# A decoder on eight cores: filler passes of two stages as eight float32 tiles, read once by VectorE

## The chip, the cores and the metric

One Trainium2 chip, all eight cores, one launch. Each core takes four of the 32 batches (four "slots") and holds a copy of every weight. The metric is the device time in microseconds of the slowest core. Engines are called TensorE (PE; its weight loads are PEld), VectorE (DVE), ScalarE (ACT), GpSimd (POOL) and SyncE (SP).

## The reference

Two decoder layers with norms behind each residual, on `x` of 32 x 100 x 256 and a context of 32 x 1444 x 64:

```python
x = _layernorm(x + _L0_attn_ref(x, ...))              # phi(q) * cumsum(phi(k) * v)
x = _layernorm(x + _L0_xattn_ref(x, ctx_512, ...))    # causal softmax, 16 heads of 16
x = _layernorm(x + _L0_ffn_ref(x, W1, W2))            # rounded to a grid of 0.1, gelu
x = _layernorm(x + _L1_attn_ref(x, ...))              # 32 heads of 8, rotary, int8-like rounding
x = _layernorm(x + _L1_xattn_ref(x, ctx_512, ...))    # 16 heads over all 1444 keys
x = _layernorm(x + _L1_ffn_ref(x, ...))               # silu-gated
```

What the change adds is in none of these lines: its products go into PSUM banks that nothing of the result reads.

## The kernel before

Every engine runs its own program in one block, and semaphores order them. The first four sublayers are the "front": a list of stages (`FRONT`, line 65) that all engines walk in the order of `front_order()`, which yields pairs of a stage and a slot. Slots 0 and 1 go ahead, slots 2 and 3 follow one group of stages later. An engine does its part of a stage in `front(j, stage)`; where it has none, nothing is issued. The last sublayers are a second list, `ITEMS`, walked afterwards.

Around the change the order of the pairs is: `x0_pause` of slots 0 and 1; the last round of the first cross attention of 0 and 1; turn and values of round 3 of slots 2 and 3; `oT1` of 0 and 1; `x0_pause` of 2 and 3; the last round of 2 and 3; `out_x0` of 0 and 1; `oT1` of 2 and 3; `ln2` of 0 and 1; `out_x0` of 2 and 3; `xT2` of 0 and 1; `ln2` of 2 and 3; `hid_a` of 0 and 1; `hid_b` of 0 and 1.

In them, TensorE does: scores, turns (transposes, line 733) and values of the attention; `oT1`, two transposes of the attention's result (`flip`, line 675); `out_x0`, the projection; `xT2`, two transposes of the normed rows; `hid_a` and `hid_b`, the two halves of the first feed-forward product. `x0_pause` has no work of its own. VectorE has no part in `oT1`; in `out_x0` it adds the residual and takes the statistics (lines 1256, 1243, 1246), in `ln2` it normalises (line 1251), in `hid_a` and `hid_b` it rounds (line 1347). GpSimd takes the root between the statistics and `ln2` (line 1550). ScalarE copies what TensorE turned.

Behind some stages TensorE issues filler passes, whose results are not read (line 642):

```python
def fill(n):
    for _ in range(2 * n):
        mm(psum[:, ACC, 0:2 * P], ident_b[:], filler)
```

The table `FILL` (line 393) gives their number by stage; `x0_pause` and `oT1` have 1 each, so two passes of 256 bfloat16 columns behind each slot. All matmuls go through `mm` (line 635). PSUM has 8 banks: the front's slots use 0, 5, 6 and 7, bank 2 is the fillers', banks 1, 3 and 4 are used later. `hid` holds one tile of 128 x 800 float32 for each slot; it is first written in `hid_a`. `ones` is a 128 x 128 float32 tile of ones, `HPB` is 4, `T` is 100, `LAT` is 64. Ahead of `hid_b` of slot 0 (`ROUND_AT`), TensorE adds up the weights' magnitudes into bank 3.

Of the kernel before, what the change touches and what calls it, by code (L numbers as in the profile page):

```python
# [25 lines left out]
ALU = mybir.AluOpType  # L26
ACT = mybir.ActivationFunctionType
AX = mybir.AxisListType
# [4 lines left out]
SLOTS = 4  # L33
# [5 lines left out]
LAT = 64  # L39
# [14 lines left out]
HPB = 4  # L54
# [39 lines left out]
def front_order():  # L94

    taken = 0
    for g in range(len(GROUPS)):
        for stage in GROUPS[g]:
            for j in range(HALF):
                yield stage, j  # L100
        while taken < g + 1 - lag_of(g):
            for stage in GROUPS[taken]:
                for j in range(HALF, SLOTS):
                    yield stage, j
            taken += 1
# [45 lines left out]
def decoder_kernel(nc, a):  # L151
    B, T, _ = a["x"].shape
# [4 lines left out]
    with ExitStack() as ctx:  # L157
        def sb(name, shape, dt=F32):
            return ctx.enter_context(nc.sbuf_tensor(name, shape, dt))
# [3 lines left out]
        def sem(name):  # L163
            if name not in sems:
                sems[name] = ctx.enter_context(nc.semaphore(name))
            return sems[name]
# [6 lines left out]
        ones = sb("ones", [P, P])  # L173
# [37 lines left out]
        def per_slot(name, shape, dt=F32):  # L211
            return [sb(f"{name}{j}", shape, dt) for j in range(SLOTS)]
# [26 lines left out]
        hid = per_slot("hid", [P, FC, T])  # L239
# [21 lines left out]
        normed = attn  # L261
# [20 lines left out]
        drec = sb("drec", [P, HU])  # L282
# [36 lines left out]
        psum = ctx.enter_context(nc.psum_tensor("psum", [P, 8, 512], F32))  # L319
# [66 lines left out]
        def need_round(eng, name, j, r, R):  # L386
# [3 lines left out]

        FILL = {"x0_pause": 1, "oT1": 1, "ln3": 1, "normed": 2, "quant_x": 3, "quant_xT": 1, "qkv1": 1, "rope": 2, "low1": 3,
                "qT1": 1, "kT1": 1, "kT1_pause": 4, ("a1", 0, "scores"): 2, ("a1", 0, "turn"): 2, ("a1", 1, "scores"): 2,
                "quant_o": 3, "out_a1": 2}
        FILL_TURN, FILL_QUERY, FILL_MAX, FILL_ROW, FILL_CHUNK = 4, 2, 1, 4, 4
# [3 lines left out]
        def early_bank(n):  # L400
            return psum[:, EARLY_BANKS[n % len(EARLY_BANKS)], :]
# [231 lines left out]
        def _(pe):  # L633
            def mm(out, lhsT, rhs, start=True, stop=True):
                return nc.tensor.matmul(out, lhsT, rhs, start=start, stop=stop)  # L635
# [6 lines left out]
            def fill(n):  # L642
                for _ in range(2 * n):
                    mm(psum[:, ACC, 0:2 * P], ident_b[:], filler)

            def prepare_head(n):

                h, third = divmod(n, 3)
                i = h % 2
                at = h % 2 * LAT  # L650
                if third == 0:
                    pe.wait_ge(sem(f"head_weights{i}"), 16 * 3 * (h // 2 + 1))
                    if h >= 1:
                        pe.wait_ge(sem("head_high"), h)
                    for c in range(2):
                        last = mm(psum[0:QH, 1, c * LAT:(c + 1) * LAT], qrT_h[i][:, c * QH:(c + 1) * QH], krT_h[i])
                    last.then_inc(sem("qrkr"), 1)
                elif third == 1:
                    if h >= 1:
                        pe.wait_ge(sem("head_stored"), h)  # L660
                    mm(psum[at:at + LAT, 3, 0:D], kckv_h[i], woT_h[i])
                    pe.wait_ge(sem("qrkr_sb"), h + 1)
                    for c in range(2):
                        last = mm(psum[0:KX, 1, 2 * LAT:3 * LAT], kcqT_h[i][:, c, :], qrkr[i][:, c, :], c == 0, c == 1)
                    last.then_inc(sem("cqk"), 1)
                else:
                    pe.wait_ge(sem("cqk_sb"), h + 1)
                    for c in range(DC):
                        last = mm(psum[:, 3, D + c * LAT:D + (c + 1) * LAT], wq_h[i][:, c * P:(c + 1) * P], cqk[i])
                    last.then_inc(sem("head_weights_used"), 1)  # L670
# [179 lines left out]
            def early_keys(k):  # L850

                need(pe, "keys_rotated", 0)
                if k >= len(EARLY_BANKS):
                    pe.wait_ge(sem("early_low"), k - len(EARLY_BANKS) + 1)
                turn_keys(early_bank(k), 0, k).then_inc(sem("early_keys"), 1)
# [43 lines left out]
            def walk(items):  # L899
                for item in items:  # L900
# [7 lines left out]
                    if what == "row" and i == 0:  # L908
                        pe.wait_ge(sem("head_stored"), HX)
                        fill(FILL_ROW)  # L910
                    if what == "chunk" and i == 0:
                        fill(FILL_CHUNK)
                    if what == "front":
                        front(i, k)
                        fill(FILL.get(k, 0))
                    elif what == "out_begin":
                        project_heads(take(("out", i, 0)), i, 0, EARLY_HEADS)
# [91 lines left out]
            for stage, j in front_order():  # L1009
                if (stage, j) == (ROUND_AT, 0):  # L1010
                    pe.wait_ge(sem("wabs"), 1)
                    mm(psum[:, 3, 0:2], ones[:], wstat[:, 0:2]).then_inc(sem("wabs_sum"), 1)
                front(j, stage)
                fill(FILL.get(stage, 0))
                if (stage, j) in PREPARE:
                    prepare_head(PREPARE[stage, j])
                if (stage, j) in EARLY_KEYS:
                    early_keys(EARLY_KEYS[stage, j])
# [191 lines left out]
        def _(dve):  # L1210
            V = nc.vector
# [8 lines left out]
            def round_weights():  # L1220

                dve.wait_ge(sem("wabs_sum"), 1)
                V.tensor_scalar(wstat[:, 2:3], psum[:, 3, 0:1], 1.0 / (D * NQKV), EPS, ALU.mult, ALU.max)
                V.tensor_scalar(wstat[:, 3:4], psum[:, 3, 1:2], 1.0 / (D * D), EPS, ALU.mult, ALU.max)\
                    .then_inc(sem("wscale"), 1)
                dve.wait_ge(sem("wscale"), 1)
                V.reciprocal(wstat[:, 4:6], wstat[:, 2:4]).then_inc(sem("wscale"), 1)
                V.tensor_scalar(wstat[:, 6:8], wstat[:, 2:4], 1.0 / 127.0, None, ALU.mult).then_inc(sem("wscale"), 1)
                dve.wait_ge(sem("wscale"), 3)

                dve.wait_ge(sem("wabs"), 1)
                for n, (w, wi, width) in enumerate(((w_qkv, w_qkv_i, NQKV), (w_out, w_out_i, D))):
                    t = wtmp[:, :, 0:width]
                    V.tensor_scalar(t, w[:], wstat[:, 4 + n:5 + n], MAGIC, ALU.mult, ALU.add).then_inc(sem("wround"), 1)
                    dve.wait_ge(sem("wround"), 3 * n + 1)
                    V.tensor_scalar(t, t, MAGIC, -1.0, ALU.subtract, ALU.max).then_inc(sem("wround"), 1)
                    dve.wait_ge(sem("wround"), 3 * n + 2)
                    V.tensor_scalar(wi[:], t, 1.0, None, ALU.min).then_inc(sem("wround"), 1)
                    dve.wait_ge(sem("wround"), 3 * n + 3)
# [164 lines left out]
            def prepare_head(n):  # L1404

                h, third = divmod(n, 3)
                if third == 2:
                    dve.wait_ge(sem("head_high"), h + 1)
                    V.scalar_tensor_tensor(out=score_w[:, 1, :, h, :], scalar=WSCALE, in1=score_w[:, 0, :, h, :],
                                           in0=psum[:, 3, D:D + DC * LAT].rearrange("p (c d) -> p c d", c=DC),  # L1410
                                           op0=ALU.mult, op1=ALU.subtract).then_inc(sem("head_stored"), 1)

            def ones_row(j):

                V.memset(keyT_lo[j][LAT:LAT + 1, :], 1.0).then_inc(sem("key_ones"), 1)
# [6 lines left out]
            def lower_keys(j, k, w):  # L1422

                dve.wait_ge(sem("key_again"), j * NPIECE + k + 1)
                lo, hi = chunk_at(k * CPIECE), chunk_at((k + 1) * CPIECE)
                return V.tensor_tensor(keyT_lo[j][0:LAT, lo:hi], w[0:LAT, 0:hi - lo], keyT_hi[j][0:LAT, lo:hi],
                                       ALU.subtract)
# [87 lines left out]

            for stage, j in front_order():
                front(j, stage)
                if (stage, j) == (ROUND_AT, 0):
                    round_weights()
                if (stage, j) in PREPARE:  # L1520
                    prepare_head(PREPARE[stage, j])
                if (stage, j) in EARLY_KEYS:
                    k = EARLY_KEYS[stage, j]
                    lower_keys(0, k, early_bank(k)).then_inc(sem("early_low"), 1)
                if (stage, j) == ("hid_a", SLOTS - 1):
                    ones_row(0)
# [185 lines left out]
```

## Time and profile before

| What | us |
|---|---|
| median of the two runs shown (533.33 and 534.01) | 533.67 |
| span of the profiled execution, slowest core | 530.3 |
| spans of all eight cores | 527.1 to 530.3 |
| TensorE busy | 478.7 (90%) |
| VectorE busy | 345.7 (65%) |
| ScalarE busy | 230.8 (44%) |
| GpSimd busy | 272.7 (51%) |

The span runs from the first to the last instruction of the profiled execution; the time list has no time of its own for that execution, and the median of the runs lies 3.4 us above its span. The share of busy time is a mean over stages with different limits, and the ends of matmuls are modelled, so a row's last pass lasts longer by the row than it holds the engine. What an operation on the path costs is read from the starts of its neighbours.

### The profile page before, as it was taken

Reading aid. Unit: us, or ns where it says so; the run is one execution under the profiler, and the core shown is the slowest. Engines: PE = TensorE matmul, PEld = TensorE weight load, DVE = VectorE, ACT = ScalarE, POOL = GpSimd, SP = SyncE. Lnnn points to the kernel's source line nnn. Section 1 sums busy time; section 2 is a strip of 40 time slices with the busy share of each in tenths; the row PEclk is TensorE's granted clock in tenths of the full one; section 3 lists DMA queues with packets and bytes.
Section 4 is the critical chain, followed back from the end, with each engine's and each line's share of the span. In section 5 each row is a group of like instructions: output and inputs, shape, how many; then the busy total and the mean of one; then the engine's idle time right before and its main releaser. Section 6 shows DMA issues by size and latency. Waiting matters only on the chain.

```text
span 530.3 us, 10602 instructions; the slowest of 8 cores (527.1 to 530.3 us)
## 1 busy us (share of the span) xinstructions
PE 478.7 (90%) x4078; PEld 342.0 (64%) x4078; DVE 345.7 (65%) x655; ACT 230.8 (44%) x638; POOL 272.7 (51%) x268
## 2 busy tenths in 40 slices
PE   3989899897999999887898889998999989999995
PEld 3956568785777676655565546776667766665574
DVE  1486857477557777856677877748867488677142
ACT  1723443123445565313653544446534465364411
POOL 9055511114393420111886886637866368777701
PEclk9999999999999999979998989999999999999998
DMA  7950000002112222370000000000000000000000
GB/s 208 290 156 1 2 1 1 0 4 68 36 37 70 70 71 55 93 232 1 2 1 11 5 2 1 1 6 19 0 1 1 6 19 1 2 2 0 2 1 17
DMA packets 13756, 19.86 MB, mean 37 GB/s; under 512 B 2523, under 2 KB 9976, under 8 KB 13578
## 3 DMA queue, kind: packets, MB, share of 16 engines
q1 hardware_dynamic: 13706, 19.18, 12.8%
q8 instruction: 33, 0.54, 0.4%
q14 instruction: 17, 0.14, 0.1%
HBM read 18.20 MB, written 0.41 MB: 35 GB/s over the span
## 4 chain that ended last, share of the span: by engine, by line
PE 63%; DVE 11%; ACT 10%; POOL 8%; issue 5%; DMA 1%; SPq 0%; POOLq 0%; ACTq 0%; DVEq 0%
PE psum L635 60%; POOL scores L1642 6%; ACT prob_ring L1025 3%; ACT probsT L1025 2%; PE psum L733 2%; ACT parts L1025 2%; DVE pmax L1491 1%; DMA a_bo<-in_L_attn_bo 1%; DVE xf_tok L1251 1%; PE psum L675 1%; DVE stat L1243 1%; ACT out_w L1025 1%; ACT q_hl L1025 1%; PE psum L847 1%; PE psum L823 0%
## 5 line engine op out<-in xcount | busy, mean ns | idle before, releaser
L1025 ACT ACTIVATE prob_ring<-psum 120x400 f32<-120x400 f32 (+2 forms) x224 | 100.7, 466 | 158.3 <-PE psum L635 156.6
L1642 POOL TENSOR_TENSOR scores<-scores,prob_ring 120x800 f32<-120x800 f32 x63 | 119.4, 1895 | 28.6 <-ACT prob_ring L1025 23.2
L1491 DVE TENSOR_REDUCE pmax<-psum 100x2 f32<-100x960 f32 (+1 forms) x96 | 108.0, 1157 | 25.6 <-PE psum L635 25.5
L635 PE MATMUL psum<-prob_ring,ctx_tok 120*64 120x200 f32 (+1 forms) x768 | 77.9, 346 | 0.0
L635 PE MATMUL psum<-q_hl,hid 128*120 128x400 f16 (+1 forms) x192 | 68.0, 354 | 7.0 <-ACT q_hm L1025 2.9
L635 PEld LDWEIGHTS psum<-prob_ring,ctx_tok 120*64 120x64 f32 (+1 forms) x768 | 52.0, 140 | 22.2 <-issue 8.0
L635 PE MATMUL psum<-hid,q_hl 128*100 128x480 f16 (+1 forms) x192 | 56.3, 375 | 10.0 <-DVE pmax L1491 4.8
L635 PEld LDWEIGHTS psum<-q_hl,hid 128*120 128x120 f16 (+1 forms) x192 | 25.3, 132 | 40.4 <-ACT prob_ring L1025 20.3
L635 PE MATMUL psum<-q_hm,kblock 65*121 65x400 f16 (+1 forms) x144 | 48.1, 334 | 0.0
L1642 POOL TENSOR_TENSOR scores<-prob_ring 121x800 f32<-121x800 f32 x16 | 31.1, 1942 | 30.3 <-ACT prob_ring L1025 30.0
L1565 POOL TENSOR_TENSOR kblock<-expq,rows_sb 128x400 f16<-128x400 f16 x32 | 26.5, 853 | 32.7 <-PE psum L635 24.4
L635 PE MATMUL psum<-ones,ident_b 128*128 128x256 bf16 x296 | 42.4, 278 | 0.0
L1547 POOL TENSOR_TENSOR stat<-stat,eps 100x1 f32<-100x1 f32 x16 | 3.6, 228 | 75.2 <-DVE stat L1246 75.2
L635 PE MATMUL psum<-prob_ring 64*96 64x64 f32 (+3 forms) x224 | 38.7, 295 | 2.3 <-ACT score_w L1025 1.4
L1269 DVE TENSOR_REDUCE rowmax<-psum 100x4 f32<-100x400 f32 x48 | 27.2, 568 | 17.3 <-PE psum L635 17.2
L635 PEld LDWEIGHTS psum<-prob_ring 64*96 64x96 f32 (+3 forms) x224 | 27.2, 178 | 15.9 <-issue 13.9
L635 PEld LDWEIGHTS psum<-hid,q_hl 128*100 128x100 f16 x192 | 22.3, 127 | 21.4 <-DVE pmax L1491 5.2
L1501 DVE RECIPROCAL drec<-psum 128x200 f32<-128x200 f32 x16 | 22.5, 1407 | 16.1 <-PE psum L635 16.1
L1025 ACT ACTIVATE probsT<-psum 100x400 f32<-100x400 f32 x48 | 23.7, 504 | 20.2 <-PE psum L635 17.4
L635 PEld LDWEIGHTS psum<-ones,ident_b 128*128 128x128 bf16 x296 | 28.2, 100 | 6.2 <-issue 1.5
L1271 DVE TENSOR_TENSOR scores<-psum,rowmax 100x400 f32<-100x400 f32 x48 | 27.6, 575 | 1.6
L1547 POOL TENSOR_TENSOR xstat<-xstat,eps 100x1 f32<-100x1 f32 x8 | 1.5, 189 | 48.0 <-DVE xstat L1246 48.0
(190 smaller groups left out, 884.6 us busy)
## 6 DMA issues: line engine op xcount, KB each, us to landing
prob_ring<-in_head_w SPq DMA_DIRECT2D x16, 288.0 KB, 3.1
f_W<-in_L_ffn_W SPq DMA_DIRECT2D x2, 1024.0 KB, 11.7
prob_ring<-in_head_w SPq DMA_DIRECT2D x16, 96.0 KB, 3.2
ctx_tok<-in_ctx SPq DMA_DIRECT2D x4, 360.0 KB
a_weights<-in_a_weights SPq DMA_DIRECT2D x1, 1024.0 KB
prob_ring<-in_head_w SPq DMA_DIRECT2D x16, 64.0 KB, 3.3
f_W<-in_L_ffn_w_gate SPq DMA_DIRECT2D x1, 1024.0 KB, 7.9
a_weights<-in_L_ffn_w_up SPq DMA_DIRECT2D x1, 1024.0 KB, 10.7
```

Source lines behind the costliest of these rows:

```text
L635: return nc.tensor.matmul(out, lhsT, rhs, start=start, stop=stop)
L675: last = nc.tensor.transpose(out[:, c * T:(c + 1) * T], src[:, c * P:(c + 1) * P], (ident if dtype == F32 else ident_b)[0:T, 0:T])
L733: last = nc.tensor.transpose(bank[0:T, h * T:(h + 1) * T], scores[j][:, h, :], ident[0:T, 0:T])
L847: last = nc.tensor.transpose(out[0:LAT, at:at + K], key[j][0:K, c, :], ident[0:K, 0:K])
L1025: return nc.scalar.activation(out, in_, func, **kw)
L1243: V.bn_stats(st[:, 0:6], t[:]).then_inc(sem("vector_step"), 1)
L1269: V.tensor_reduce(rowmax[j][:], raw, AX.X, ALU.max).then_inc(sem("vector_step"), 1)
L1271: V.tensor_tensor(scores[j][:], raw, rowmax[j][:].unsqueeze(2).broadcast_to([T, HPB, T]), ALU.subtract).then_inc(half_sem(tag + "_shifted" ...
L1491: V.tensor_reduce(pmax[:, 2 * heads:2 * heads + 2, piece:piece + 1], w[0:T, :, 0:chunk_at((piece + 1) * CPIECE) - chunk_at(piece * CPIECE) ...
L1501: V.reciprocal(drec[:], w[:, 0:HU]).then_inc(sem("dve_read"), 1)
L1565: G.tensor_tensor(blocks[j][:, r % 2, :, :], keysT[j][:, r // per:r // per + 1, :].broadcast_to([P, HPB, T]), rows[:, at:at + HPB].unsquee ...
L1642: G.tensor_tensor(psums[0:K, :, :], old[0:K, :, :], prob[g % 4][0:K, :, :], ALU.add)\
```

## The change

Two stages leave the `FILL` table and go into a list, `TILED`. Behind them, for each slot, TensorE issues sixteen float32 matmuls in place of the two bfloat16 passes: two rounds over eight tiles of 32 rows (of `ones`) by 64 output columns. The four groups of rows write to four banks (1 to 4), the two halves of columns to the two halves of the partitions. The last of the sixteen counts up `tiles_filled`. Behind `oT1` of slot 3, VectorE waits for all eight counts and reads: a memset and two transposes in the scratch of `hid`, two scalings out of banks 1 and 2, and a maximum out of bank 3. Ahead of `hid_b` of slot 0 TensorE waits for that reading, as the weight sum goes into bank 3.

```diff
+        TILED = ("x0_pause", "oT1")
-        FILL = {"x0_pause": 1, "oT1": 1, "ln3": 1, "normed": 2, "quant_x": 3, "quant_xT": 1, "qkv1": 1, "rope": 2, "low1": 3,
+        FILL = {"ln3": 1, "normed": 2, "quant_x": 3, "quant_xT": 1, "qkv1": 1, "rope": 2, "low1": 3,
...
+            def fill_tiles():
+
+                moving = [ones[32 * g:32 * (g + 1), 0:T].unsqueeze(1).broadcast_to([32, HPB, T]) for g in range(4)]
+                for _ in range(2):
+                    for g in range(4):
+                        for half in range(2):
+                            last = mm(psum[half * LAT:(half + 1) * LAT, 1 + g, 0:HPB * T], ones[32 * g:32 * (g + 1), 0:LAT],
+                                      moving[g])
+                last.then_inc(sem("tiles_filled"), 1)
...
                 if (stage, j) == (ROUND_AT, 0):
                     pe.wait_ge(sem("wabs"), 1)
+                    pe.wait_ge(sem("tiles_read"), 1)
                     mm(psum[:, 3, 0:2], ones[:], wstat[:, 0:2]).then_inc(sem("wabs_sum"), 1)
                 front(j, stage)
                 fill(FILL.get(stage, 0))
+                if stage in TILED:
+                    fill_tiles()
...
+            def read_tiles():
+
+                n = len(TILED) * SLOTS
+                flat = [b[:].rearrange("p f t -> p (f t)") for b in hid]
+                dve.wait_ge(sem("tiles_filled"), n)
+                V.memset(flat[2], 0.5).then_inc(sem("tiles_step"), 1)
+                V.tensor_scalar(flat[0][:, 0:HPB * T], psum[:, 1, 0:HPB * T], 1.0, None, ALU.mult, ALU.max,
+                                accum_out=drec[:, 0:1]).then_inc(sem("tiles_step"), 1)
+                dve.wait_ge(sem("tiles_step"), 2)
+                V.tensor_scalar(flat[1][:, 0:HPB * T], psum[:, 2, 0:HPB * T], 1.0, drec[:, 0:1], ALU.mult, ALU.max,
+                                accum_out=drec[:, 1:2]).then_inc(sem("tiles_step"), 1)
+                V.transpose(out=flat[3], in_=flat[2])
+                V.transpose(out=flat[0][:, 0:768].rearrange("p (b s c) -> p b s c", b=12, s=2)[:, :, 0, :], in_=flat[2][:, 0:384])\
+                    .then_inc(sem("tiles_step"), 1)
+                dve.wait_ge(sem("tiles_step"), 4)
+                V.tensor_reduce(drec[:, 2:3], psum[:, 3, 0:HPB * T], AX.X, ALU.max).then_inc(sem("tiles_read"), 1)
...
                 front(j, stage)
+                if (stage, j) == (TILED[-1], SLOTS - 1):
+                    read_tiles()
```

## Rows read from the trace of the kernel before

**Rows 1.** Page, the span in 40 slices of 13.3 us: TensorE's granted clock

```profile
PEclk9999999999999999979998989999999999999998
```

**Rows 2.** Chain that ended last, 68 to 100 us: start us, us, what

```profile
78.28 0.19 DVE stat L1246
...
79.53 0.42 DVE xf_tok L1251
...
80.00 0.39 PE psum L675 x2
...
86.23 0.59 DVE hid L1347
```

**Rows 3.** Timeline of TensorE, 62 to 95 us: start us, us, line, out<-in, count [idle before]

```profile
70.18 0.60 PE L635 MATMUL psum<-ones,ident_b 128*128 128x256 bf16 x4
...
71.87 0.55 PE L733 MATMUL psum<-ident_sb,scores 100*100 100x100 f32 x4 [0.27 <-DVE scores L1271]
...
73.37 0.38 PE L635 MATMUL psum<-probsT,vaug 100*32 100x100 f32 x8 [0.49 <-ACT out_raw L1025]
73.68 0.39 PE L675 MATMUL psum<-ident_sb,attn 100*128 100x100 f32 x2
...
74.30 0.82 PE L635 MATMUL psum<-ones,ident_b 128*128 128x256 bf16 x6
74.96 0.49 PE L635 MATMUL psum<-picks_sb,kv 128*100 128x68 f32 x4
75.28 1.92 PE L635 MATMUL psum<-x_Wout,xf_feat 128*100 128x256 f32 x8
77.04 0.34 PE L675 MATMUL psum<-ident_sb,attn 100*128 100x100 f32 x2
...
77.83 1.94 PE L635 MATMUL psum<-x_Wout,xf_feat 128*100 128x256 f32 x8
...
80.37 3.81 PE L635 MATMUL psum<-xf_feat,f_W 128*128 128x100 f32 x32
```

**Rows 4.** Timeline of TensorE elsewhere: untiled float32 passes, then value pairs

```profile
62.34 0.84 PE L635 MATMUL psum<-kblock,qT 128*100 128x400 f32 x2
63.01 0.33 PE L635 MATMUL psum<-mask,ident_b 100*100 100x400 bf16 x1
...
303.68 1.57 PE L635 MATMUL psum<-prob_ring,ctx_tok 120*64 120x200 f32 x16
305.08 0.51 PE L635 MATMUL psum<-ptotal,ones 121*64 121x200 f32 x4
305.52 0.38 PE L635 MATMUL psum<-q_hl,hid 128*120 128x400 f16 x1
```

**Rows 5.** VectorE's groups by form: shapes, count, busy us, mean ns, idle before

```profile
L1491 DVE TENSOR_REDUCE pmax<-psum 100x2 f32<-100x960 f32 x64 | 71.2, 1152 | 8.1 <-PE psum L635 8.1
...
L1269 DVE TENSOR_REDUCE rowmax<-psum 100x4 f32<-100x400 f32 x48 | 27.2, 568 | 17.3 <-PE psum L635 17.2
...
L1501 DVE RECIPROCAL drec<-psum 128x200 f32<-128x200 f32 x16 | 22.5, 1407 | 16.1 <-PE psum L635 16.1
...
L1415 DVE MEMSET fhid<- 1x1444 f16 x1 | 1.3, 1262 | 0.4 <-issue 0.4
...
L1236 DVE TENSOR_SCALAR fhid<-fhid 128x768 f32<-128x768 f32 x1 | 0.6, 560 | 0.0
...
L1236 DVE TENSOR_SCALAR fhid<-fhid 128x512 f32<-128x512 f32 x1 | 0.4, 428 | 0.0
...
L1223 DVE TENSOR_SCALAR wstat<-psum 128x1 f32<-128x1 f32 x1 | 0.2, 151 | 0.0
```

**Rows 6.** TensorE's idle times: two timeline rows, then a stretch with its granted clock

```profile
125.42 0.26 PE L675 MATMUL psum<-ident_b,quant 100*128 100x100 bf16 x2 [2.30 <-DVE quant L1303]
...
225.02 0.36 PE L675 MATMUL psum<-ident_sb,xf_tok 100*128 100x100 f32 x2 [2.35 <-DVE xf_tok L1251]
...
226.00:228.00 2.00, 2.00 (x14) 1.66 (x12) 1.55 (x5) 0.00 (x0) 0.19 (x1) 0.61 1.02 319
```

## The prediction

> **What bounds the kernel now.** I read the 40 slices of the page first. TensorE's clock shows 9 from the start to slice 17, and the edited stages lie in slices 6 and 7 [rows 1], so no lost clock can be won back there. Then the chain of waits around the edited stages. From 68 to 94 us it never leaves the engines: it runs through the attention's last round, the residual and norm of slots 0 and 1 (VectorE to 78.28, then GpSimd's root), `ln2` on VectorE at 79.53, the flip at 80.00, and TensorE's first feed-forward layer, to VectorE's rounding at 86.23 [rows 2]. No DMA stands in it, so nothing there absorbs a late start: what delays `hid_a` at 80.4 delays the end by the same amount. The timeline of TensorE [rows 3] then shows where the eight edited calls lie. `x0_pause` of slots 0 and 1 is the row at 70.18; `oT1` of slot 0 and 1 are the flips at 73.68 and just ahead of 74.30; the six passes at 74.30 are the fill of `oT1` slot 1 and of `x0_pause` slots 2 and 3; `oT1` of slots 2 and 3 starts at 77.04. All lie on or next to the chain. The reader is to see that TensorE works almost without a gap from 73.37 to 80: each fill here is paid for, at 0.11 us a pass (six from 74.30 to 74.96; so 0.44 for the four at 70.18).
>
> **Cost of one new call.** Sixteen matmuls with 400 float32 columns each. A float32 product appears as two passes: the untiled ones at 62.34, 2 instructions of 400 columns, hold the engine until 63.01, so 0.333 us a pass [rows 4]. Thirty-two passes one after the other are 10.67 us. How many run at once? The value pairs, halves of 64 columns, issue 16 passes of 200 columns in 1.40 us (303.68 to 305.08) where one at a time needs 16 x 0.167 = 2.67: two at once [rows 4]. The front's values use four tiles of 32 columns: 8 passes of 100 columns in 0.31 us until the flip at 73.68 [rows 3], 0.21 without a change of tiling (below), where one at a time needs 8 x 0.085 = 0.68: about four at once, two rounds of 0.085 and 0.04 for staggered starts. So both sorts of column tile overlap fully. Tiles of 32 rows appear nowhere in this trace. Bounds of a call: eight at once, 4 x 0.333 = 1.33 us; four 2.67; two 5.33; one 10.67. I take eight, since each kind of tile that the trace has fills all its places, plus 0.07 for the starts: 1.40 us.
>
> A change between tiled and untiled costs about 0.1 us: the four ptotal passes at 305.08 are two rounds of 0.167, yet the next product starts 0.44 later [rows 4]. I take the way in at the same price.
>
> **Where it lands.** *Slots 0 and 1 of `x0_pause`:* 2 x 1.40 + 0.2 = 3.0 us in place of 0.44, so TensorE is 2.56 us later. The turn at 71.87 had waited for VectorE's scores (0.27 idle by its row, and 0.09 more that a modelled end hides) [rows 3], which gives 0.36 back. ScalarE's exp, its copy and the value product at 73.37 follow, 2.2 us late, at 75.57. *The next four calls* (`oT1` 0 and 1, `x0_pause` 2 and 3): 8 old passes (0.88 us) go, 5.6 us and four changes of tiling come (three calls stand in a row), 6.0 us: 5.1 more, sum 7.3. TensorE's last products (74.96) start at 82.3, `out_x0` (75.28) at 82.6, the flip of 77.04 at 84.34. *`oT1` 2 and 3:* two flips of 0.175, two calls, three changes: 3.45 us, so the tiles end at 87.8; with the 0.17 by which a modelled end outlasts a pass and a start delay, VectorE sees the count at 88.0.
>
> **VectorE's new work** stands in its queue after the residuals of `out_x0` 0 and 1 and ahead of `ln2` 0, 1 and all that follows; it waits for the eighth count. The residuals are done by 78.28 + 0.19 + 7.3 = 85.8 [rows 2], so VectorE idles some 2 us. Then it works through the reading, priced by [rows 5]: memset of 800 elements at the rate of the 1444 one (1.26 us), 0.70; two scalings of 400 PSUM columns, 0.57 each as the maximum over 400, with 0.15 each for reading the accumulator (the row of one column); transposes of 800 and 384 elements; that maximum itself, 0.57; 0.1 for three waits on itself. The trace has no transpose. Lower bound: the SBUF scaling of 768 (0.56) and of 512 elements (0.43), 0.99 together; upper bound: the reciprocal's 1.407/200 = 7.0 ns an element, 8.3 us. I take the slope of the two maxima, (1152 - 568)/560 = 1.04 ns an element and 0.15 each, so 0.98 and 0.55, since a transpose writes all it reads at one plain pass as these read. Sum 4.4 us (3.5 without accumulator reads and with the low transposes; 11.2 with the high).
>
> So `ln2` 0 starts at 92.4 in place of 78.41. `ln2` 1 follows some 0.35 later, as one such operation takes 0.42 by its row [rows 2] and the next starts a little ahead of that end (GpSimd's root, which it waited for before, is then long done) and, 0.45 after that, the flip `xT2` 1 at 93.2 in place of 80.00: **13.2 us late**, and with it `hid_a`, `hid_b` and the rest. Queued behind on VectorE are the residuals of slots 2 and 3; they come ahead of `hid_a`'s rounding at 86.23 by the old distance. TensorE's new wait before the weight sum in `hid_b` is for a reading that ended before `ln2` 0: nothing. The memory traffic is nothing too: no DMA changes, and the scratch `hid` is idle until `hid_a` is rounded.
>
> The profiled execution spanned 530.3 us, 3.4 below the median of the two runs shown, 533.67; a sum of 13.2 puts the span at 543.5 and the time at 533.67 + 13.2 = 546.9 us. The bounds of the terms: tiles at 1.33 without staggered starts, changes at 0.05, and reading at 3.5 give 11.3 us (545.0); reading at 11.2 gives 20.0 us (553.7).
>
> **The rivals.**
> *The clock falls.* After `out_x0` 2 and 3 (8 passes, 1.94 us less the 0.17 of the last end) [rows 3] TensorE idles from 89.7 to 92.85, about 3.2 us, ahead of `hid_a`. In this trace an idle 2.35 us until 225.02 was followed by a granted clock of 0.61 at 226 to 228, the lower of the two levels (1.2 and 2.4 GHz) for most of it; yet after the idle 2.30 us until 125.42 [rows 6] the slice of the page still shows 9 [rows 1]. The layer's 32 passes take 3.65 us (3.81 with the last end [rows 3]); a pass of 100 float32 columns streams 0.083 us at the higher level, of the 0.114 that each takes, and 0.167 at the lower: 32 x 0.053 = 1.7 us, 548.6 us.
>
> *Row groups overlap only in part.* Nothing here runs two groups of rows at once. Six at a time instead of eight make a call 0.38 us longer in each of eight: 550 us. Four at a time: 8 x 1.33 = 10.7 us more, 557.6. Two at a time, the columns alone: 578.9; one, 621.5. For them speaks only that the order of issue puts both passes of a product next to each other on one tile; against them, the values with the same order, four at once. The Trainium skill (TensorE: Matmul & The Clock Gate, Part 3: Packing small matmuls — row/col tiling) reports a speedup of 3.07 for four row tiles of 512 columns; as an estimate, with two column halves that is 6.1 at a time, a call of 1.74 us, and 549.6 us. No run here shows row tiles.
>
> *Not slower by 2%.* The tiles' float32 passes stream twice as fast as untiled ones. Place: all eight calls; price: 0.67 us less in each, 5.3 in all, 541.6 us. It decides from a call under about 1.09 us (13.2 less 10.7 us is 2.5, over eight calls 0.31). Against it: a float32 column takes 0.83 ns in every pass, in tiles (0.167/200) or not [rows 4], twice the 0.42 of the bfloat16 fill [rows 3]. A reading at its lower bound alone doesn't get there.
>
> *It does nothing:* the passes and reads sit in idle time. Against it: TensorE's rows from 73.37 to 80 [rows 3] have no such room, and the reading stands ahead of `ln2`, which is on the chain.
>
> **How the numbers follow.** Eight at once with the clock held 0.60 (546.9), with the clock fallen 0.20 (548.6), six or four at once 0.08, two or one 0.04, fast passes or hidden work 0.08. The range of 542 to 555 holds the first two with all bounds of their terms (545.0 to 553.7, and 1.7 us more for all but the dearest reading) and six at a time; fast passes lie just under it, four at once above, so about 2 in 10 stay out. About 2%, 10.7 us, is what a measurement of this kernel tells from no change. Of the first case perhaps 0.03 falls under that. Slower: 0.57 + 0.20 + 0.12 = 0.89; same 0.10; faster 0.01.
>
> **What would show each step.** In the profile after: a call of 32 passes lasting 1.4 us, the values product of 73.37 at 75.6, the flip of 77.04 at 84.3, VectorE's memset at 88.0 and its last maximum ending at 92.4, `ln2` 0 next, `hid_a` at 93.6, and later rows 13.2 us later. Calls of 2.7 us or more, a transpose above 1 us by far, a clock under 1.00 at 93 to 97, or VectorE's reading off the chain would make it wrong.

## The result, and the profile after

The changed kernel takes 548.46 us (548.12 and 548.81) against 533.67: a ratio of 1.0296 with a 95% interval of 1.0216 to 1.0376, slower by 14.8 us. The forecast was 546.9, in a range of 542 to 555. The profiled execution spans 547.0 us on its slowest core, core 3 as before. In some executions, of the kernel before too, the cores of one die run at a lower granted clock; times and ratios here are of the others.

TensorE's timeline of the changed kernel, core 3 (start us, us, line, out<-in, count), answers to [rows 3]:

```profile
72.01 2.94 PE L636 MATMUL psum<-ones 32*64 32x400 f32 x64
74.88 0.57 PE L636 MATMUL psum<-picks_sb,kv 128*100 128x68 f32 x4
...
77.57 0.39 PE L686 MATMUL psum<-ident_sb,attn 100*128 100x100 f32 x2
77.89 1.60 PE L636 MATMUL psum<-ones 32*64 32x400 f32 x32
79.42 0.39 PE L686 MATMUL psum<-ident_sb,attn 100*128 100x100 f32 x2
79.75 4.29 PE L636 MATMUL psum<-ones 32*64 32x400 f32 x96
83.96 0.57 PE L636 MATMUL psum<-picks_sb,kv 128*100 128x68 f32 x4
84.37 1.92 PE L636 MATMUL psum<-x_Wout,xf_feat 128*100 128x256 f32 x8
86.12 0.34 PE L686 MATMUL psum<-ident_sb,attn 100*128 100x100 f32 x2
...
89.77 1.97 PE L636 MATMUL psum<-x_Wout,xf_feat 128*100 128x256 f32 x8
94.35 0.71 PE L686 MATMUL psum<-ident_sb,xf_tok 100*128 100x100 f32 x4 [2.61 <-DVE xf_tok L1265]
95.17 5.44 PE L636 MATMUL psum<-xf_feat,f_W 128*128 128x100 f32 x32
100.45 0.30 PE L636 MATMUL psum<-wstat,ones 128*128 128x2 f32 x2
```

The first call starts at 72.01, where the first old filler started at 70.18. Of that, 0.1 is the way into the tiles (86.12 to 86.39 is 0.27, where 77.04 to 77.21 was 0.17 before); 1.73 us arose earlier in the program, where nothing was changed, and is taken off below. It is scatter of the program's start: over the eight cores of one execution the first call starts at 69.82 to 71.58 before and at 69.96 to 72.15 after, while `hid_a` follows it by 10.2 us on every core before and by 23.2 to 23.3 after. Three things are to be seen. A call of 32 passes takes 1.53 us from its first pass to the next untiled one (77.89 to 79.42), two in a row 2.87, three in a row 4.21. TensorE then idles 2.61 us ahead of `xT2`, waiting for `ln2` (line 1265). And the 32 passes of `hid_a`, 3.65 us before, take 5.28 (95.17 to 100.45).

VectorE's timeline in the same execution shows what it does meanwhile:

```profile
90.15 0.72 DVE L1432 MEMSET hid<- 128x800 f32 x1 [2.60 <-PE psum L636]
90.79 0.51 DVE L1433 TENSOR_SCALAR_CACHE_REDUCE hid<-psum 128x400 f32<-128x400 f32 x1
91.22 0.08 DVE L1433 DVE_READ_ACCUMULATOR hid<-psum 128x1 f32 x1
91.34 0.63 DVE L1436 TENSOR_SCALAR_CACHE_REDUCE hid<-psum,drec 128x400 f32<-128x400 f32 x1
...
91.90 1.01 DVE L1438 STREAM_TRANSPOSE hid<-hid 128x800 f32<-128x800 f32 x1
92.83 0.54 DVE L1439 STREAM_TRANSPOSE hid<-hid 128x384 f32<-128x384 f32 x1
93.40 0.57 DVE L1442 TENSOR_REDUCE drec<-psum 128x1 f32<-128x400 f32 x1
93.89 0.73 DVE L1265 TENSOR_SCALAR xf_tok<-xf_tok,stat 100x256 f32<-100x256 f32 x2
```

It idles 2.60 us for the tiles, reads for 3.74 us, and only then gets to `ln2`. The chain of the same core, 68 to 112 us, answers to [rows 2]:

```profile
89.92 0.22 issue
...
93.98 0.33 DVE xf_tok L1265
...
102.66 0.59 DVE hid L1361
```

It now runs through the tiles, the reading and `ln2`, and GpSimd's root is off it. The rounding that stood at 86.23 is at 102.66: 16.43 us later, 14.70 without the 1.73. The stretches from 95 us on of the same core (busy us of PE, PEld, DVE, ACT, POOL, then granted clock, DMA share, GB/s) show why `hid_a` is slow:

```profile
95.00:97.00 2.00, 1.89 (x14) 1.83 (x13) 1.88 (x6) 1.97 (x6) 1.04 (x3) 0.79 0.00 0
97.00:99.00 2.00, 2.00 (x11) 2.00 (x11) 0.94 (x2) 1.31 (x2) 0.57 (x2) 0.50 0.00 0
99.00:101.00 2.00, 2.00 (x17) 2.00 (x17) 0.35 (x1) 0.00 (x0) 0.00 (x0) 0.85 0.00 0
```

The granted clock is 0.50 in the middle stretch, the lower of the two levels, and a fall is there on all eight cores. It does not cover the whole stage on core 3: about half of the 32 passes run at it, and there they start 0.21 us apart in place of 0.11. On two cores it lasts longer, and `hid_a` takes 6.90 us on core 0 (93.88 to 100.78) and 6.45 on core 2; on the other six it takes 5.28. TensorE's timeline of core 0:

```profile
93.88 7.07 PE L636 MATMUL psum<-xf_feat,f_W 128*128 128x100 f32 x32
```

### The profile page after: what moved, and what is told of

The parts are those of the page before. It is cut to its first block, busy times and chain, and to the rows that moved or that the text cites. A ratio compares the mean times of both kernels' runs of the same rounds, so it can differ in the third digit from the quotient of the medians.

```text
span 547.0 us, 11091 instructions; the slowest of 8 cores (541.5 to 547.0 us)
## 1 busy us (share of the span) xinstructions
PE 492.2 (90%) x4318; PEld 348.2 (64%) x4318; DVE 349.8 (64%) x663; ACT 231.5 (42%) x638; POOL 272.7 (50%) x268
## 4 chain that ended last, share of the span: by engine, by line
PE 65%; DVE 10%; ACT 10%; POOL 7%; issue 5%; DMA 1%; SPq 0%; POOLq 0%; ACTq 0%; DVEq 0%
PE psum L636 61%; POOL scores L1675 6%; ACT prob_ring L1039 2%; ACT probsT L1039 2%; PE psum L744 2%; ACT parts L1039 2%; DMA a_bo<-in_L_attn_bo 1%; DVE pmax L1522 1%; DVE xf_tok L1265 1%; PE psum L686 1%; ACT out_w L1039 1%; ACT q_hl L1039 0%; PE psum L858 0%; DVE stat L1257 0%; PE psum L834 0%
## 5 line engine op out<-in xcount | busy, mean ns | idle before, releaser
L1675 POOL TENSOR_TENSOR scores<-scores,prob_ring 120x800 f32<-120x800 f32 x63 | 119.4, 1896 | 28.5 <-ACT prob_ring L1039 23.2
L636 PE MATMUL psum<-ones,ident_b 128*128 128x256 bf16 x280 | 39.9, 278 | 0.0
L636 PEld LDWEIGHTS psum<-ones,ident_b 128*128 128x128 bf16 x280 | 26.7, 100 | 5.7 <-issue 1.0
L1598 POOL TENSOR_TENSOR kblock<-kT,rows_sb 128x400 f32<-128x400 f32 x16 | 13.5, 858 | 24.0 <-ACT kT L1039 14.5
```

The lines of the kernel that those rows point to most:

```text
L1598: G.tensor_tensor(blocks[j][:, r % 2, :, :], keysT[j][:, r // per:r // per + 1, :].broadcast_to([P, HPB, T]), rows[:, at:at + HPB].unsquee ...
L1675: G.tensor_tensor(psums[0:K, :, :], old[0:K, :, :], prob[g % 4][0:K, :, :], ALU.add)\
```

## The experiments

Every ratio below is to the kernel before in runs on the same chip. Theory A has the forecast's calls of 1.40 us on the chain and its reading ahead of `ln2`, and with them what was a rival in the forecast: a clock that falls in the idle time. The rivals are B, only the reading costs, and C, the clock has no part in it.

**The tiles without the reading.**

```diff
-                    pe.wait_ge(sem("tiles_read"), 1)
...
-                if (stage, j) == (TILED[-1], SLOTS - 1):
-                    read_tiles()
```

> The tiles stay, VectorE's reading and TensorE's wait for it go. Theory A (the eight calls stand on the chain at 1.40 us each, the reading of some 3.8 us stands ahead of `ln2`, and the idle time that it makes costs 1.6 us of clock in `hid_a`): `xT2` starts as soon as `out_x0` of slots 2 and 3 is issued, 10.1 us later than before the change, and the layer keeps the full clock: 543.8 us, 1.019 of before. Theory B (TensorE has room for the tiles and only the reading costs): within 1 us of before, 533 to 535 us.

542.14 us, ratio 1.0195 (1.0157 to 1.0233). TensorE's timeline, core 7:

```profile
88.95 1.97 PE L636 MATMUL psum<-x_Wout,xf_feat 128*100 128x256 f32 x8
90.76 0.51 PE L686 MATMUL psum<-ident_sb,xf_tok 100*128 100x100 f32 x4
91.52 3.81 PE L636 MATMUL psum<-xf_feat,f_W 128*128 128x100 f32 x32 [0.26 <-ACT xf_feat L1038]
95.17 0.30 PE L636 MATMUL psum<-wstat,ones 128*128 128x2 f32 x2
```

`xT2` follows `out_x0` without a gap, `hid_a` takes its 3.65 us, and the granted clock is 1.00 from 92 to 102 us on all cores. B falls: the tiles alone make two thirds of the loss. What is left for reading and clock is 1.01% or some 5 us; the profiles show 2.8 us of later start of `hid_a` and 1.63 of clock.

**No filler at all.** The same two edits, and the call of `fill_tiles` goes too.

> Neither tiles nor the old bfloat16 passes in the two stages, and no reading. The old passes were priced at 0.11 us each on the chain: 0.44 at the first two calls, of which 0.36 went into a wait, 0.88 at the next four, and 0.22 more ahead of `ln2` of slot 1, which had 0.7 us of waiting for GpSimd to spare. Theory A: 1 to 1.3 us faster than before, 532.4 to 532.7 us, if the granted clock stays at 1.00 without them. A rival, that these passes kept the clock up: slower than before by up to 2 us.

531.85 us, ratio 1.0007 (0.9979 to 1.0036). The 1 us is neither shown nor refuted in the time, which is the slowest core's, since it lies within the interval. The core in the middle does show it: 526.5 us against 527.5, the median over the runs of each kernel. The profile shows what stands against it on the slowest cores. TensorE's timeline of core 2 has:

```profile
76.03 2.97 PE L636 MATMUL psum<-x_Wout,xf_feat 128*100 128x256 f32 x8
```

and the stretches of the same core, with the granted clock (0.50) third from the right:

```profile
76.00:78.00 2.00, 2.00 (x7) 1.45 (x7) 0.71 (x4) 0.39 (x2) 0.00 (x0) 0.50 0.00 0
```

`out_x0` of slots 0 and 1, 1.92 us in [rows 3], takes 2.97 at the lower clock, on cores 2 and 3 of this execution; the other six kept 1.00, as all eight did before. That fits old passes that cost about what they saved; one profiled execution of each kernel does not show it. No variant here beats the kernel before.

**The idle time covered.**

```diff
                 if stage in TILED:
                     fill_tiles()
+                if (stage, j) == ("out_x0", SLOTS - 1):
+                    for _ in range(24):
+                        mm(psum[:, 4, 0:2 * P], ident_b[:], filler)
```

> The changed kernel with 24 plain bfloat16 passes (0.108 us each, 2.6 us) put behind `out_x0` of slot 3, into the time in which TensorE idles for the reading; they go to bank 4 and nothing waits for them. Theory A (the idle time halves the clock in `hid_a`): the 32 passes of `hid_a` take 3.65 us again in place of 5.3, granted clock 1.00 there, 1.6 us less than the changed kernel: 546.9 us. Rival C (the tiles, not the idle time, take the clock down, or the clock has no part in it): no gain, 548.5 us.

545.21 us, ratio 1.0254 (1.0212 to 1.0296). As its interval overlaps that of the changed kernel, both ran once more, on one chip:

> The changed kernel as it is, beside the covered one on the same chip. Theory A: ratio 1.026 to 1.030 to the kernel before, and `hid_a` at the lower clock on nearly all cores.

> The changed kernel with 24 plain passes in TensorE's idle time, on the same chip as the changed one. Theory A: granted clock 1.00 in `hid_a` on all cores and 1.6 us less than the changed kernel, 0.3% of the time. Rival C (the clock in `hid_a` does not set the time): the same as the changed kernel.

The changed kernel: 548.13 us, 1.0314 (1.0276 to 1.0351); the covered one: 544.25 us, 1.0252 (1.0210 to 1.0294). TensorE's timeline of the covered kernel, core 6:

```profile
90.65 2.78 PE L636 MATMUL psum<-ones,ident_b 128*128 128x256 bf16 x24
93.42 0.72 PE L686 MATMUL psum<-ident_sb,xf_tok 100*128 100x100 f32 x4
94.24 3.81 PE L636 MATMUL psum<-xf_feat,f_W 128*128 128x100 f32 x32
97.90 0.30 PE L636 MATMUL psum<-wstat,ones 128*128 128x2 f32 x2
```

`xT2` waits for VectorE as before, but `hid_a` is back at 3.66 us, and the granted clock is 1.00 from 92 to 102 us on all eight cores in both runs. C falls in the profile: work in the gap, and nothing else, gives the 1.6 us back. The tiles are the same in both kernels, so they do not take the clock down in `hid_a` by themselves; that the gap would do so without them is not shown. The medians differ by 3.9 us, more than that, though the two intervals still overlap a little. The slowest cores show where the rest may lie: core 0 of the changed kernel spans 547.1 us at a mean clock of 0.981, core 6 of the covered one 541.2 at 0.993.

Core 0 of the changed kernel lost clock at other places too. Whether that follows from the first fall was not tried.

**Fewer tiles.** The same sixteen products on four tiles of rows in one half of the columns:

```diff
-            def fill_tiles():
+            def fill_tiles(half_of):
...
-                for _ in range(2):
+                for _ in range(4):
                     for g in range(4):
-                        for half in range(2):
+                        for half in (half_of,):
...
-                    fill_tiles()
+                    fill_tiles(TILED.index(stage))
```

`half_of` is 0 in `x0_pause` and 1 in `oT1`.

> The same sixteen products a call, but all on one half of the columns (the lower one in `x0_pause`, the upper in `oT1`), so that four tiles of 32 rows and not eight are there. Theory A (each tile runs by itself, so a call is rounds of 0.335 us): eight rounds a call, 2.75 us, 1.34 more in each of eight calls: 559.2 us. A rival in which the number of tiles does not set the time of a call (issue or weight loads do): 548 to 550 us.

555.72 us, ratio 1.0464 (1.0409 to 1.0518), an interval that holds the expected 559.2 (1.048 of 533.67). TensorE's timeline, core 0:

```profile
79.83 2.92 PE L636 MATMUL psum<-ones 32*64 32x400 f32 x32
82.68 0.39 PE L686 MATMUL psum<-ident_sb,attn 100*128 100x100 f32 x2
83.00 7.02 PE L636 MATMUL psum<-ones 32*64 32x400 f32 x96
```

A call is 2.85 us, eight rounds of 0.335 and the changes of tiling, so rows of tiles run side by side as columns do. Three calls in a row took 6.95 us (83.00 to 89.95) and not 8.2. That is four rounds less, as if `oT1` of slot 1 (upper half) and `x0_pause` of slot 2 (lower half) overlapped at their border; this was not tried by itself.

**Two tiles.** First both halves of the columns on one group of rows, the weights `ones[0:32, 0:LAT]` and `moving[0]` for every `g`:

> The sixteen products of a call all read the first 32 rows of `ones`, so only two tiles are there, the two halves of columns; banks and counts stay. Theory A (a call is as many rounds of 0.335 us as its 32 passes need with one pass on each tile): sixteen rounds, 5.4 us, 4 us more in each of eight calls than with eight tiles: 548 + 32 = 580 us. A rival in which the tiles only seem to overlap, because starts and ends are modelled: no change, 548 us.

622.14 us, ratio 1.1721 (1.1661 to 1.1781), 42 us above what theory A gave. Then two groups of rows, in one half of the columns: the loop of the four-tile kernel with `g % 2` in place of `g` in weights and `moving`:

> Sixteen products a call on two tiles again, but now two groups of rows with one half of the columns (lower in `x0_pause`, upper in `oT1`) in place of two halves of columns with one group of rows. The columns-only kernel fell to a granted clock of 0.50 although TensorE was never idle, and its rounds took twice the 0.336 us of the first ones. If two tiles at a time are too few to hold the clock, whichever they are: rounds of 0.336 us for the first microseconds, then 0.67, and about 615 to 622 us. If the columns or the repeated rows did it: 0.336 us throughout and 575 to 580 us.

579.73 us, ratio 1.0914 (1.0861 to 1.0966). First the columns, core 1: a call and the flip behind it in TensorE's timeline, then three stretches with the granted clock third from the right:

```profile
94.30 10.93 PE L636 MATMUL psum<-ones 32*64 32x400 f32 x32
105.16 0.59 PE L686 MATMUL psum<-ident_sb,attn 100*128 100x100 f32 x2
```

```profile
72.00:75.00 3.00, 3.00 (x20) 1.25 (x18) 1.17 (x3) 0.00 (x0) 0.00 (x0) 1.00 0.00 0
75.00:78.00 3.00, 3.00 (x12) 1.09 (x10) 0.00 (x0) 0.00 (x0) 0.00 (x0) 0.55 0.00 0
78.00:84.00 6.00, 6.00 (x20) 2.15 (x18) 0.00 (x0) 0.00 (x0) 0.00 (x0) 0.50 0.00 0
```

Then the rows, core 0, by the same two views:

```profile
86.71 5.59 PE L636 MATMUL psum<-ones 32*64 32x400 f32 x32
92.23 0.39 PE L686 MATMUL psum<-ident_sb,attn 100*128 100x100 f32 x2
```

```profile
72.00:84.00 12.00, 12.00 (x71) 4.86 (x70) 2.20 (x4) 0.00 (x0) 0.00 (x0) 1.00 0.00 1
```

Both make sixteen rounds of two passes. The rows take 5.52 us a call, 16 x 0.336 and the changes of tiling. The columns take 10.86, 16 x 0.67, because the granted clock falls to 0.50 some 3.6 us into the first call (71.67) and is there in all later calls, though TensorE is not idle within a call. On seven of the eight cores it returns to 1.00 once for a short while. So the number of rounds was right and the clock wrong. What in one group of rows takes the clock down was not separated further.

**Shorter passes.** The same tiles with bfloat16 operands, `filler[...]` in place of `ones[...]` in weights and `moving`:

> The tiles as they are, but with bfloat16 operands (the words of `ones` read as pairs of bfloat16, a one and a zero), so that a product is one pass of 0.167 us and not two of 0.333. Theory A: a call is two rounds of 0.167 and 0.07 for starts, 0.40 us, 1.0 less in each of eight calls; reading and idle time stay, and with them the lower clock: 548.2 - 8 = 540.2 us at a before of 532.4 (ratio 1.015). Theory B (only the reading costs): no change from the changed kernel, ratio 1.030.

539.92 us, ratio 1.0171 (1.0136 to 1.0205). TensorE's timeline, core 7, has a call of 16 passes at 0.47 us, 1.06 less than with float32, and `hid_a` at 6.16 us, about three quarters of its passes at the lower clock:

```profile
75.10 0.55 PE L636 MATMUL psum<-ones 32*64 32x400 bf16 x16
75.57 0.39 PE L686 MATMUL psum<-ident_sb,attn 100*128 100x100 f32 x2
...
86.31 6.33 PE L636 MATMUL psum<-xf_feat,f_W 128*128 128x100 f32 x32
92.47 0.30 PE L636 MATMUL psum<-wstat,ones 128*128 128x2 f32 x2
```

On cores 0 and 2 `hid_a` keeps its 3.65 us after the same idle 2.58 us, so here the clock fell on six of the eight, where the expectation had it fallen.

The calls are as forecast from the length of the passes. This settles that it is the streaming of the passes, not their number of products, that the calls cost.

**A shorter reading.** Both transposes go:

> VectorE's reading without its two transposes (1.01 and 0.54 us by the rows of the changed kernel, 1.46 from start to start). Theory A: the reading stands ahead of `ln2`, so 1.46 us go from the chain; TensorE's idle time falls from 2.6 to 1.15 us, after which the granted clock stays at 1.00 in `hid_a`, and another 1.6 us go: ratio 1.024; with the clock still falling 1.027. Rival (the reading is hidden behind the tiles or behind TensorE's products): no change, 1.030.

543.60 us, ratio 1.0250 (1.0207 to 1.0292). The interval holds both expected values and nearly the changed kernel's too, so the time alone decides little. TensorE's timeline of core 3 shows the 1.4 us gone from its wait, and the clock falling nonetheless, as on six of the eight cores:

```profile
92.49 0.71 PE L686 MATMUL psum<-ident_sb,xf_tok 100*128 100x100 f32 x4 [1.23 <-DVE xf_tok L1265]
93.31 5.44 PE L636 MATMUL psum<-xf_feat,f_W 128*128 128x100 f32 x32
```

**The reading behind `ln2`.**

```diff
-                if (stage, j) == (TILED[-1], SLOTS - 1):
+                if (stage, j) == ("ln2", 1):
                     read_tiles()
```

> VectorE's reading stays whole but stands behind `ln2` of slot 1 in its queue and no longer ahead of slot 0's. Theory A: `xT2` and `hid_a` start as without any reading, but the residuals and norms of slots 2 and 3 and `hid_a`'s rounding queue behind the reading; TensorE waits for that rounding ahead of `hid_b`, about 1.9 us: 1.0195 without reading plus 0.0036, ratio 1.023. A rival, that the place in the queue makes no difference because the engine's total counts: 1.030; another, that the reading is fully hidden here: 1.0195.

545.12 us, ratio 1.0272 (1.0243 to 1.0302). TensorE's timeline, core 7:

```profile
95.83 0.30 PE L636 MATMUL psum<-wstat,ones 128*128 128x2 f32 x2
97.83 5.44 PE L636 MATMUL psum<-xf_feat,f_W 128*128 128x100 f32 x32 [1.70 <-DVE hid L1361]
```

The wait moved as expected: `hid_a` starts early, and TensorE waits 1.70 us for the rounding that queues behind the reading. That wait then costs the clock in `hid_b` (5.28 us in place of 3.63), which the expectation had left out: 1.023 and 1.65 us, 0.3%, make 1.026.

## Why the prediction was right, and where it was not

*The cost of a call* was right. Eight passes ran at once: 1.40 us and a change of tiling at either end, 1.60, were forecast; 1.53 and the way in of 0.1 were measured. The kernels with four and two tiles follow the same rounds. One product after the other would be 10.67 us. The estimate from the Trainium skill's speedup of four row tiles (TensorE: Matmul & The Clock Gate, Part 3: Packing small matmuls — row/col tiling) was a call of 1.74 us; the trace is under that, at 1.53.

*Where it lands* was right to 0.1 us up to the last two calls, after 1.73 us from earlier in the program are taken off: the flip of 73.68 came 2.16 us later (2.2 forecast), the last products 7.27 (7.3), the flip of 77.04 7.35 (7.3). The last two calls with their flips took 3.65 us (86.12 to 89.77) in place of 3.45.

*VectorE's reading* was mis-sized by two errors of opposite sign. It began at 90.15 in place of 89.73 (88.0 and the 1.73): 0.2 us of that are the last two calls, and most of the rest is the 0.22 us that the chain has between the last tile's modelled end and the memset. It took 3.74 us in place of 4.4: the accumulator reads took 0.08 and not 0.15, and the operations overlap by up to 0.1 us each. The transposes took 1.01 and 0.54 us, so the slope of the maxima (0.98 and 0.55) was the right price, and the reciprocal's bound far off. In sum `hid_a` started 13.07 us later (95.17 less 80.37 less 1.73), where 13.2 was forecast.

*The clock* is the step that failed, by one of the forecast's own signs (a clock under 1.00 at 93 to 97). The likeliest case let `hid_a` keep the full clock (0.60, 546.9 us); the rival in which the clock falls had 0.20 and 548.6 us, and it is what happened. The measured time lies in the range, which held this rival as well as the likeliest case.

The choice rested on an idle 2.30 us at 125 us after which the page still showed 9 [rows 6]; against it stood the 2.35 us at 225. Both were readings of core 3. The same trace has eight cores: the lower clock followed the idle time at 125 us on one of them and that at 225 us on five. That is six of sixteen, where the forecast gave the fall a quarter of the chance that it shared with the held clock. On the edited spot it came on all eight cores after 2.61 us, on six of eight after 1.23 us without transposes, and in `hid_b` on all eight after 1.70. Yet the length of the wait does not decide alone. In the kernel before, an idle 1.82 us ahead of sixteen passes in a row was followed by the full clock on all eight cores, here core 3 in TensorE's timeline and in a stretch with its clock of 1.00:

```profile
94.51 3.70 PE L635 MATMUL psum<-f_W,hid 128*100 128x256 f32 x16 [1.82 <-ACT hid L1025]
```

```profile
96.00:98.00 2.00, 2.00 (x11) 1.56 (x10) 0.00 (x0) 0.00 (x0) 0.00 (x0) 1.00 0.00 0
```

What else decides, the tiles ahead of the wait for instance, stays open.

That the fall cost 1.63 us, close to the 1.7 of the rival, is luck. The rival had all 32 passes at the lower clock and each 0.053 us longer; on core 3 about half of them were, each 0.10 us longer. On cores 0 and 2, where the fall lasted longer, it cost 3.25 and 2.80.

13.07 and 1.63 make 14.7 us, against 14.8 between the medians. That closeness is luck in part as well, with two runs of each kernel: the repeat gave a ratio of 1.0314, some 17 us. What makes up the 2 us between is not shown.

*The other rivals* were wrong as forecast. Partial overlap of row groups falls with the calls of 1.53 us; fast passes with the 0.336 us of a round; hidden work with the kernel that has tiles alone.

## What to carry to other kernels

Price a filler by the stretch it stands in: if its engine has no gap there, every pass is paid for, and a reader queued ahead of another stage's work adds its whole length. Idle times of 1.2, 1.7 and 2.6 us ahead of a dense stage were each followed by the lower clock on six to eight of eight cores here, one of 1.82 us in the kernel before on none. So a new wait is priced with and without that loss, core by core from the waits that the trace already has, and if it must stay, cheap passes belong into it: 24 of them took 1.6 us off `hid_a`. Small tiles are worth their number at once, here eight, while the clock holds; a call was as long as its passes over eight, plus 0.1 us for each change of tiling.

## What the runs showed of the hardware that was not expected

A TensorE that is never idle can lose its clock. With two tiles on one group of 32 rows the granted clock fell to 0.50 within the first two calls and was there for nearly all of the others, on every core; with two tiles on two groups of rows it stayed at 1.00 through all calls. And the plain passes of two stages, whose place the tiles took, may have held the clock after all: in the one profile without them it fell in `out_x0` on two of eight cores, where the forecast had seen nothing at stake.
